# Moving one weight chunk's rounding and its check behind the softplus and dt steps of the first block

## What was changed

On ScalarE the rounding of chunk 4 moves from ahead of the copy of xp to behind the softplus steps and ahead of the logarithm. On VectorE the check of chunk 4 moves from ahead of the parts "log" and "dt" to behind them. Nothing else is edited.

```
@@ scalar, first block
                 part("features", 0, 0)
                 rounding(3)
-                rounding(4)
                 part("proj", 0, 0)
...
                 part("softplus", 0, 0)
+                rounding(4)
                 part("log", 0, 0)
                 for j in range(5, 7):
                     rounding(j)
@@ vector, first block
                 modulation(2)
                 by_feature(0)
-                check(4)
                 part("log", 0, 0)
                 dve.wait_ge(ln_ready.sem, 1)
                 part("dt", 0, 0)
+                check(4)
                 modulation(3)
                 check(5)
```

## What the kernel has to compute

```
mod = (silu(c) @ wmod).reshape(8, 6, 1, -1)      # for both layers; wmod is 512 x 3072
sa, ca, ga, sb, cb, gb = mod[:, 0] ... mod[:, 5]
ga = (2 * (ga >= 0) - 1) * max(|ga|, 0.25)       # gb likewise
h  = layernorm(x) * (1 + ca) + sa
A  = -exp(A_log)
xp = h @ x_proj_w.T                              # dt_in, B, C
dt = softplus(dt_in @ dt_proj_w.T + dt_proj_b)
dA = exp(dt * A);  dBx = dt * B * h
state = dA * state + dBx;  y = state . C  + D * h
...
out = (silu(h2 @ Wg.T * ag) * (h2 @ Wu.T * au)) @ Wd.T * ad
```

## Where the time went without the edit

| what | value |
|---|---|
| median of 3 runs | 1560.16 us (1556.53, 1560.16, 1569.55) |
| the profiled execution | 1558.03 us, of which the span is 1556.2 us |
| mean granted TensorE clock | 0.946 |
| PE busy | 1331.7 us (86% of the span) |
| VectorE (DVE) busy | 1114.0 us (72%) |
| ScalarE (ACT) busy | 749.7 us (48%) |
| GpSimd (POOL) busy | 216.8 us (14%) |
| first block: next block's first scan starts at | 85.24 us |

### Profiler output for the unedited kernel

The page is one execution under the profiler, slowest core; times in us unless marked ns, Lnnn a source line. Parts: engine busy times, 40 slices in busy tenths (PEclk is TensorE's granted clock), DMA queues, the critical chain, the costliest instruction groups (busy, mean ns, idle before and its releaser), DMA issues. The chain is left out here.

```text
span 1556.2 us, 23773 instructions
## 1 busy us (share of the span) xinstructions
PE 1331.7 (86%) x9154; PEld 996.3 (64%) x9154; DVE 1114.0 (72%) x1035; ACT 749.7 (48%) x1548; POOL 216.8 (14%) x230
## 2 busy tenths in 40 slices
PE   6656798897989889897989769999999999999886
PEld 1244676665767667675767547777676867686665
DVE  3799999999999999999953555555555556454432
ACT  4655666646575664656351343434343343434242
POOL 0000101001010100000120112313131313122112
PEclk9878899999999999999999779999999999999898
DMA  9621211211121121112113552352615161516010
GB/s 367 250 107 55 89 56 68 90 68 38 62 90 55 68 89 68 45 67 96 65 48 102 144 132 68 104 96 76 122 56 135 62 135 61 123 50 137 9 42 21
DMA packets 61592, 140.63 MB, mean 90 GB/s; under 512 B 14240, under 2 KB 31904, under 8 KB 53344
## 3 DMA queue, kind: packets, MB, share of 16 engines
q1 hardware_dynamic: 61536, 139.86, 29.6%
HBM read 113.61 MB, written 25.69 MB: 90 GB/s over the span
## 5 line engine op out<-in xcount | busy, mean ns | idle before, releaser
L754 DVE TENSOR_TENSOR_SCAN l_early<-l_early 128x2048 f32<-128x2048 f32 x64 | 282.8, 4418 | 11.5 <-ACT l_early L608 9.4
L806 PE MATMUL pv<-l_early,fr_ident 128*128 128x256 f32 x1024 | 244.8, 395 | 35.2 <-DVE l_early L763 35.2
L806 PEld LDWEIGHTS pv<-l_early,fr_ident 128*128 128x128 f32 x1024 | 201.6, 199 | 80.8 <-DVE l_early L763 40.3
L608 ACT ACTIVATE l_early<-l_early,l_A 128x255 f32<-128x255 f32 x512 | 210.7, 500 | 49.6 <-DVE l_early L740 35.6
L822 PE MATMUL gu<-l_h2h,w 128*128 128x256 f32 (+1 forms) x704 | 193.8, 312 | 43.3 <-DVE l_hh L780 24.8
L822 PE MATMUL gu<-l_h2l,w 128*128 128x256 f32 (+1 forms) x704 | 178.2, 290 | 0.0
L822 PEld LDWEIGHTS gu<-l_h2h,w 128*128 128x128 f32 (+1 forms) x704 | 137.4, 195 | 57.7 <-DVE l_hh L780 29.0
L832 PE MATMUL op<-w,l_hh 128*128 128x512 f32 (+1 forms) x352 | 164.4, 595 | 8.5 <-DVE l_hh L780 8.5
L1514 DVE TENSOR_REDUCE l_nm<-l_bank 128x6 f32<-128x768 f32 x128 | 118.1, 953 | 72.4 <-PE l_bank L1608 71.5
L763 DVE TENSOR_TENSOR l_early<-l_early,shared 128x2048 f32<-128x2048 f32 x64 | 146.0, 2282 | 0.0
L726 DVE TENSOR_TENSOR l_early<-l_early,shared 128x2048 f32<-128x2048 f32 x64 | 145.3, 2271 | 0.0
(11 more groups left out here) (191 smaller groups left out, 2641.1 us busy)
## 6 DMA issues: line engine op xcount, KB each, us to landing
shared<-s_bc SPq DMA_DIRECT2D x32, 1024.0 KB, 6.1
fr_late<-s_qk SPq DMA_DIRECT2D x192, 128.0 KB, 4.4
shared<-in_wmod SPq DMA_DIRECT2D x4, 2048.0 KB, 13.1
l_early<-in_w SPq DMA_DIRECT2D x8, 1024.0 KB, 13.4
s_qk<-shared SPq DMA_DIRECT2D x32, 256.0 KB, 2.2
s_qk<-fr_rpl SPq DMA_DIRECT2D x32, 256.0 KB, 2.4
shared<-in_w SPq DMA_DIRECT2D x14, 512.0 KB, 4.5
shared<-s_rows SPq DMA_DIRECT2D x24, 256.0 KB, 5.0
```

The lines of the kernel that those rows point to most:

```text
L608: ins = act.activation(dA[:, s, n, 1:T], dt[:, k, 1:T], ACT.Exp, scale=A[:, k, h * NH + n:h * NH + n + 1])
L754: dve.tensor_tensor_scan(ws, dA[:, i % DR].rearrange("p n t -> p (n t)"), ws, 0.0, ALU.mult, ALU.add).then_inc(scanned.sem, 1)
L806: ins = pe.matmul(ys[:, k], ident[:], w[:, s, n], start=False, stop=(h == HALF - 1 and k % 2 == 1 and n == NH - 1), skip_group_check=True)
```

## Expected

VectorE's own queue was taken to set the first block's end from 58 us, TensorE close under it. 6.93 - 1.65 - 2.33 = 2.95 us gained, giving 1557.3 us from the median; range 1552.5 to 1563.5.

## Measured

Change in run time: -0.25%.

| kernel | median, range, runs | ratio to before, 95% interval |
|---|---|---|
| before | 1560.61 us (1554.84 to 1569.55), 22 | |
| changed | 1556.28 us (1550.36 to 1562.55), 22 | 0.9975 [0.9963, 0.9986] |
| changed, repeated | 1557.36 us (1552.72 to 1560.46), 12 | 0.9967 [0.9951, 0.9983] |
| changed, repeated again | 1557.09 us (1553.65 to 1558.9), 12 | 0.9972 [0.9959, 0.9984] |

The ratio in each row is to the runs of before that were made beside it. The ratio 0.9975 of 1560.6 us is 3.9 us, between 2.2 and 5.8. Forecast were 2.9 us and 1557.3. The change is faster, by far less than 1%, and both repeats agree.

A forecast was written before the change was run, and what follows sets the result against it.

The forecast's parts named there:

- ScalarE without the wait: First block, ScalarE: the copy of l_xp no longer waits for chunk 4, so softplus and u come 6.93 us earlier.
- The rounding ahead of the logarithm: ScalarE: the moved copy delays the logarithm, so dt starts 4.3 us behind u instead of 2.66; cost 1.65 us.
- Rival C: ScalarE: an extra table load between copy and logarithm makes dt 1.28 us later; gain 1.6 us, 1558.5; chance 0.07.
- The check behind dt: VectorE: check 4, formerly hidden in the wait for u, stands uncovered between dtx and modulation 3; cost 2.33 us.
- The margin named for it: TensorE's last modulation matmul ends ahead of VectorE's read at modulation 5; margin 0.93 us growing to 1.8, so hidden.
- rival A: TensorE takes over as bound through slow matmuls in modulate 3, the first four free; gain down to 0, 1560; chance 0.07.
- Rival B: TensorE's clock stays low through modulations 3 to 5, costing 43 matmuls 18.5 us; slower, 1574; chance 0.03.
- SP and chunk 7: SP's queue: chunk 7 issued at about 60.3 instead of 55.73, still landing in time; hidden with about 8 us in hand.
- Rival D: Chunk 7 lands so late that check 7 waits; at the longest landing the run is 5 us behind, 1565; chance 0.03.
- The sum: VectorE in the first block: 6.93 - 1.65 - 2.33, so modulation 3 starts 2.95 us earlier.
- The stages behind: Everything after the first block comes about 2.9 us earlier, with nothing there tied to absolute time.
- a sign of being wrong: Stages behind the first block changing length by more than 3 us would show the prediction wrong; no reason was seen.

The follow-up runs named there:

- rounding behind xp: Kernel before with rounding 4 moved only behind the copy of xp, check unmoved; timed once, only its trace used: next block's first scan at 84.30 us.
- the other four: ScalarE's move only, 0.9979; changed kernel with rounding 4 behind the logarithm, 0.9968; with turns made twice, 0.9966; with rounding behind logarithm and modulate 3 before the turns, 0.9968.

## Afterwards

### Why the prediction was right

**ScalarE without the wait** was forecast as 6.93 us for u. In the changed kernel's second profile, with the projection at 38.92 as in the earlier trace rows, l_xp stood at 40.88 (forecast 40.9), the softplus at 44.53 (44.65) and u was done at 50.99 (51.13). TensorE's z took 1.99 us there and not the 3.8 set as the worst case. **Missed** was that the projection's start is not fixed: in two of three profiles it was 2.6 and 2.8 us earlier, rounding 3 became what l_xp waits for, and 1.4 us more came out. The prediction read one execution's 40.79 as a bound of the kernel.

**The rounding ahead of the logarithm** was forecast to put dt 4.3 us behind u. It is 4.25 (49.62 to 53.87). Rival C is refuted by the rows: one table load, none extra. The Trainium skill (ScalarE: Activation LUTs, section What ACT_TABLE_LOAD costs) adds a drain to every switch; here 1.32 us pass between the end of the cast and the logarithm, little more than the load of 1.28, so no drain shows, and the 1.38 us that it would have cost did not come.

**The check behind dt** was priced at 2.33 us. It took 2.21 in the row (56.34 to 58.55), and 2.15 when moved alone. Not in the prediction: leaving the check in place would have cost only 0.1 us, since ScalarE's cast leaves a wait in VectorE's queue in either order.

**TensorE** was hidden, as forecast, in all three profiles of the changed kernel. The margin named for it was wrong. The prediction compared the end of the last matmul with modulation 5 and got 0.93 us, growing to 1.8. In the three profiles of the changed kernel that distance is 1.1, 1.3 and 0.9 us (in the first, 67.14 to 68.28), so it did not grow to 1.8. (The row at 72.91 that it called a gate is line 1061; modulation 5 begins there.) The first place where the two meet is modulation 4: its matmuls end some 0.1 us ahead of the gates in before, and in before's second profile they already came late. VectorE there:

```profile
67.57 0.68 DVE L1046 TENSOR_SCALAR fr_xo<-gu 8x512 f32<-8x512 f32 x1 [0.68 <-PE gu L1131]
```

So rival A is a wait that the kernel before itself shows in one of four profiles (scan 85.85). In the changed kernel's first profile the last matmul of modulate 4 starts at 61.41 and takes 0.59, against gates at 62.31: 0.3 us. Counted on from its first matmul in the same way it is 0.5 us in the second profile and 0.1 in the third. At 0.43 us for each more slow matmul, A decides from the first or second on and not from the fifth; that no profile of the changed kernel shows the wait is in part luck. Rival B, the clock staying down, was seen in no profile.

**SP and chunk 7**: issued at 58.66, its rounding at 63.47 with no wait, or at 64.69 with a wait of 0.96 in the second profile; it was wanted at 72.66. Rival D is out, with 7 us in hand.

**The sum**: 2.95 us were forecast for the first block. With the projection at the time assumed the profile has 3.3, which is 7.07 (u) - 1.59 (rounding) - 2.21 (check): each term within 0.15 us. With the projection early it has 4.6. The timed runs have 3.9 (2.2 to 5.8). That this is near the forecast confirms little by itself, as the range of 1552.5 to 1563.5 held the unchanged kernel's 1560.2 too. What bears the forecast out are the landmarks.

**The stages behind** were taken to follow unchanged, and a change of more than 3 us in them was named as a sign of being wrong. In the first profile they took 6 us more. In before's four profiles they take 1470.1 to 1474.8 us and in the changed kernel's three 1474.2 to 1477.1, on average 3.5 more. So the traces don't bear out the step that all behind the block comes 2.9 us earlier, nor that nothing there is tied to absolute time; only the timed runs, with 3.9 us over the whole kernel, speak for it (last section).

### What to carry to other kernels

A wait for a transfer delays all that stands behind it in the same queue, needed or not. What is won by moving it back are the steps that then run before the transfer lands; here 5.7 us of wait became 3.3 to 4.6 us of time. Moving it further back, behind the logarithm, brought nothing more, because another engine stood close. When two engines run close, take the margin at each hand-over, not at the last one. Before an absolute time of one profile is used as a bound, ask which clock it was run at, and take a second profile.

### What the runs showed that was not expected

The kernel scatters in nearly fixed amounts. In the first block the projection starts either at 35.8 to 36.3 us or at 38.7 to 39.2. In layer 0's stage, each batch from the third on takes either 90.4 or 91.4 to 91.6 us from its first scan to that of the next. The first and last start of the scans, in the changed kernel's first profile and then in before's first and second:

```profile
L754 DVE TENSOR_TENSOR_SCAN l_early<-l_early x64: 4391/4417/4426, 80.6 to 776.1; 128x2048 f32<-128x2048 f32 x64
```

```profile
L754 DVE TENSOR_TENSOR_SCAN l_early<-l_early x64: 4392/4417/4427, 85.2 to 776.4; 128x2048 f32<-128x2048 f32 x64
```

```profile
L754 DVE TENSOR_TENSOR_SCAN l_early<-l_early x64: 4392/4417/4426, 85.9 to 781.3; 128x2048 f32<-128x2048 f32 x64
```

That is 695.5 us, 691.2 and 695.4. In one slow batch of the changed kernel a stretch stands at about half clock, and VectorE waits for TensorE just behind it:

```profile
293.50:296.50 3.00, 3.00 (x16) 2.98 (x15) 2.96 (x4) 1.14 (x4) 0.00 (x0) 0.52 0.95 341
```

```profile
298.57 0.48 DVE L780 SCALAR_TENSOR_TENSOR l_hh<-gu,l_vecs,l_sg 128x256 f32<-128x256 f32 x1 [0.79 <-PE op L832]
```

This is most of why the changed kernel's profiled span was longer than before's although its first block was 4.6 us shorter.

The traces also hold a pattern that is more than scatter of single profiles. Take the five intervals from the third batch on. The six profiles of kernels that round chunk 4 ahead of the softplus (before four times, VectorE's move alone, rounding behind xp) have 4 slow ones in 30: 0, 3, 0, 1, 0 and 0. The seven of kernels that round it behind (changed three times, and the other four) have 21 in 35, between 2 and 4 each. Their stage takes 694.2 to 695.5 us, against 691.2 to 693.2 in five of the other six and 695.4 in one. So in the profiles some 2 us of the first block's gain are given back there. Why, and whether it is so in the timed runs, stays open: no experiment moved the start of this stage alone. Against it stands that the three profiled executions of the changed kernel have a mean granted clock of 0.941 to 0.943 where its three sets of timed runs have 0.943 to 0.944 on average, and that the timed gain of 3.9 us (2.2 to 5.8) holds the first block's 3.3 to 4.6 with nothing given back, though also with 1 or 2 us given back.
